# Attention probabilities transposed on VectorE and through DRAM instead of on TensorE, values one slot later

## Chip, cores, metric

One core of one Trainium2 chip. The metric is the device time of one execution in microseconds. TensorE is called PE in the rows, VectorE is DVE, ScalarE is ACT, GpSimd is POOL, and SyncE, which issues all DMAs here, is SP.

## The reference

Two sequences of 512 tokens, 512 channels, float32. One layer: attention with a sliding window of 128 and grouped queries, then a feed-forward part with a base product and a routed LoRA.

```python
x = x + attn(layernorm(x))     # 32 query heads, 8 key heads, 128 wide, rotary q and k
    allowed = (j <= i) & (j > i - 128)
    attn = softmax(where(allowed, q @ k.T * sm_scale, neg))
    out  = (attn @ v).reshape(...) @ wo
x = x + ffn(layernorm(x))
    base = x @ W_base.T + b_base
    w    = normalised max(softmax(x @ W_gate.T) - 0.125 * sigmoid(x @ W_thr + b_thr), 0)   # 8 experts
    moe  = einsum(x @ A_w (rank 16 each), w, B_w) * 2
```

## The kernel before

Products keep float32 accuracy by splitting each operand into a high and a low part and doing three single-pass products (`three`, line 451): high by high, high by low, low by high.

The attention runs over 16 units (8 key heads by 2 sequences). A unit has 4 blocks of 128 queries, and also 4 query heads; one slot of the loop (line 657) handles one block of one unit and one head of a coming unit, 64 slots and a tail of 5. Each engine has an order written out by hand, and semaphores join them; all DMAs stand in one queue on SP, in order.

In slot `s` TensorE does: `transpose_probs(s - 4)` (line 545, four 128x128 transposes at line 552, into the bank `tl`), `scores(s - 3)` (line 529; four strips, each of 32 queries by 4 heads against 160 or 128 keys, into two banks `sc`), `project_head(s + 1)` (line 518, twelve matmuls of 512 columns into a bank `pj`), in the first slots key and value items, `out_projection(s - 5)` (line 573, twelve matmuls into `ob`), and `probs_v(s - 4)` (line 555, three or six matmuls into the one bank `pv`). A block with `i > 0` needs a second triple: values of neighbouring key blocks differ, and the probabilities on the block's own keys (`own_hi`, `own_lo`) multiply the difference.

Around one block: DVE's `merge` (line 1067) folds the 160 keys of a strip onto 128 columns and takes a row minimum, from the scores banks; ACT's `exp_pair` (line 766) makes the exponentials in one or two pieces per strip (`exp_strip`, line 750; line 763) with their sums; DVE's `inverse` (line 1082); the normalisation by ACT (two strips, line 775) and POOL (two strips, line 905); the transposes; ACT's `zT_split` (line 783) makes the high part `zT_hi` from `tl`, DVE's `zT_low` (line 1090) the low part; POOL's `own_parts` (lines 913 and 916) masks both; then the values, ACT's `o_split`, DVE's `o_low` (line 1094), the output projection, and DVE's `add_out` (line 1100).

A query head is rotated by ACT's `swap` (lines 726 and 727), DVE's `q_cos` (line 1055), POOL's `q_scale` (line 899) and DVE's `q_add` (line 1064). `scores` of a unit's first block waits for the `q_add` of the unit's last head (line 533); that slot is the one with `s % 4 == 3`. `rope_sin` is a single buffer, so the next `swap` waits for the `q_add` before it.

On SP a tick issues stores of items, then weight loads (line 363, each waits for POOL to have split the weight four places earlier), key loads (line 379) and value loads (line 389, which wait for `pv_done`).

The tail (from line 657 with `s >= SLOTS`, then line 678) mixes the last blocks with the second norm (`normalise_y`, line 1102), its transposes on TensorE (line 588), `down_and_gate` (line 598), the base products (line 624, twelve matmuls each) and `lora` (line 640: one float32 product of two passes per block, line 644).

Of the kernel before, what the change touches and what calls it, by code (L numbers as in the profile page):

```python
# [39 lines left out]
TAIL = 5  # L40
# [82 lines left out]
def layer_kernel(nc, x, wq, wk, wv, wo, w_base, b_base, a_gate, b_thr, b_lora, cos_t, sin_t, band, eye, out):  # L123
    ctx = ExitStack()
    with ctx:
# [30 lines left out]
        probs = sb("probs", [P, QB, PER_GROUP, P])  # L156
# [41 lines left out]
        lora_hT = rope_sin[:, :].rearrange("p (a b) -> p a b", a=QB)  # L198
# [3 lines left out]

        def strip(at, m):


            return probs[:, at % QB, m, :]

        def two_strips(at, m):
            return probs[:, at % QB, m:m + 2, :]

        def wide_place(b):
            if b < QB:
                return probs[:, b, :, :].rearrange("p h n -> p (h n)")
            return wide[:, b - QB, :]
# [20 lines left out]
        keys_dram = nc.dram_tensor("keys", (UNITS, P, SEQ), F32, kind="Internal").ap()  # L235
        values_dram = nc.dram_tensor("values", (2 * BLOCKS, P, 2, QB, D), F32, kind="Internal").ap()
# [10 lines left out]
        down_bank = [tu_bank, sc_bank[0]]  # L247
        ffn_bank = [sc_bank[1], pv_bank, ob_bank, sc_bank[1], pv_bank, ob_bank, pj_bank[0], pj_bank[1]]
# [40 lines left out]
        zT_done = sem("zT_done")  # L289
# [26 lines left out]
        loraT_done = sem("loraT_done")  # L316
        loraT_ready = sem("loraT_ready")
        ffn_done = sem("ffn_done")
# [5 lines left out]
        LAST_R = SLOTS - BLOCKS  # L324

# [8 lines left out]

        def from_strips(bank):
            return bank[:, :].rearrange("p (m h t) -> p h m t", m=QB, h=PER_GROUP)

        def by_head(ap):
            return ap.rearrange("p (h m t) -> p h m t", h=PER_GROUP, m=QB)
# [14 lines left out]
        def _(sp):  # L354
# [25 lines left out]

            def load_values(u):
# [28 lines left out]
            for tick in range(TICKS + SLOTS):  # L410
# [6 lines left out]
                for at in weights_at(tick):  # L417
                    if at + RAW < len(WEIGHTS):
                        load_weight(at + RAW)
# [20 lines left out]
                if s == SLOTS - 1:  # L440
                    sp.wait_ge(scores_done, 2 * (SLOTS - QB))
                    sp.dma_start(bl_sb, b_lora[:, :]).then_inc(up_in, 16)
            for b in range(BLOCKS):
                sp.wait_ge(result_ready, b + 1)
                sp.dma_start(out[b], result(b)).then_inc(out_stored, 16)
# [4 lines left out]
        def _(pe):  # L450
# [94 lines left out]
            def transpose_probs(at):  # L545
                pe.wait_ge(probs_a_ready, at + 1)
                pe.wait_ge(probs_b_ready, at + 1)
                wait(pe, zT_lo_ready, at)
                if at == 0:
                    pe.wait_ge(item_taken, len(ITEMS) - 3)  # L550
                for m in range(QB):
                    mm = nc.tensor.transpose(tl_bank[:, tok(m)], strip(at, m), eye_sb[:, :])  # L552
                mm.then_inc(zT_done, 1)

            def probs_v(at):
# [4 lines left out]
                wait(pe, oT_lo_ready, at)  # L560
# [4 lines left out]
                mm = three(pv_bank[:, :], (v[:, 0, :], v[:, 1, :]), (zT_hi, zT_lo), True, i == 0)  # L565
                if i:
# [3 lines left out]
                    mm = three(pv_bank[:, :], (vd[:, 0, :], vd[:, 1, :]), (own_hi, own_lo), False, True)  # L570
# [17 lines left out]
            def transpose_y(b):  # L588
                pe.wait_ge(y_normed, b + 1)
                if b < 2:  # L590
                    pe.wait_ge(q_added, SLOTS - 1 + b)
                else:
                    pe.wait_ge(y_lo_ready, b - 1)
                for c in range(KT):
                    mm = nc.tensor.transpose(pj_bank[b % 2][:, tok(c)], normed_y(b)[:, tok(c)], eye_sb[:, :])
                mm.then_inc(yT_done, 1)

            def down_and_gate(b):
                i = b % QB
                pe.wait_ge(yT_ready, b + 1)  # L600
                if b == 0:
                    pe.wait_ge(tables_in, 16 * TABLES)
                    pe.wait_ge(item_taken, len(ITEMS))
                elif b == QB - 1:
                    pe.wait_ge(exp_done, 2 * SLOTS)
                elif b == QB:
                    pe.wait_ge(lora_scaled, 1)
                for c in range(KT):
# [5 lines left out]
            def transpose_lora(t):  # L614
                pe.wait_ge(lora_scaled, t + 1)
                if t == 0:
                    pe.wait_ge(zT_lo_ready, SLOTS)
                else:
                    pe.wait_ge(loraT_ready, 1)
                for i in range(QB):  # L620
                    mm = nc.tensor.transpose(tl_bank[:, tok(i)], lora_h[:, i, :], eye_sb[:, :])
                mm.then_inc(loraT_done, 1)

            def base(b):
                if b == 0:
                    pe.wait_ge(w_lo_ready, len(WEIGHTS))
                    pe.wait_ge(exp_done, 2 * SLOTS)
                elif b == 1:
                    pe.wait_ge(oT_lo_ready, SLOTS)
                elif b == 2:  # L630
                    pe.wait_ge(resid_added, SLOTS)
                elif b < 6:
                    pe.wait_ge(result_ready, b - 2)
                else:
                    pe.wait_ge(y_lo_ready, b + 1)
# [4 lines left out]
            def lora(b):  # L640
                if b == 0:
                    pe.wait_ge(up_in, 16)
# [14 lines left out]
            for s in range(SLOTS + TAIL):  # L657
                if s == SLOTS:
                    down_and_gate(0)
                if LAG < s <= SLOTS + LAG:  # L660
                    transpose_probs(s - LAG - 1)
# [6 lines left out]
                if SLOTS < s < SLOTS + 4:  # L668
                    down_and_gate(s - SLOTS)
                if s == SLOTS + 4:  # L670
                    base(0)
# [4 lines left out]
                if SLOTS - 2 <= s < SLOTS + 4:  # L676
# [613 lines left out]
```

## Time and profile before

| | us |
|---|---|
| median of 3 runs | 676.5 (675.44 to 676.64) |
| profiled execution, time | 676.15 |
| its span | 674.4 |
| TensorE busy | 661.1 |
| ACT, POOL, DVE busy | 406.2, 461.2, 398.3 |

The granted TensorE clock is full throughout. A row of a timeline gives the start and the duration of an instruction or of several merged ones; matmuls overlap, so the step from one start to the next (0.23 us for 512 columns) and not the record's length (0.39) is what a matmul takes from the engine. A bracket names idle time before the instruction and what ended it.

### The profile page before, as it was taken

The page shows a single profiled execution, that of the slowest core. Times are in us where ns is not written, and L with a number is a line of the kernel's source. Part 1 is how long each engine was busy: PE and PEld are TensorE (multiplying, and loading weights), DVE is VectorE, ACT ScalarE, POOL GpSimd, SP SyncE. Part 2 cuts the span into 40 slices and gives each one's busy share as a digit, 9 for nine tenths or more (in the row PEclk, how much of TensorE's full clock was granted, in tenths as well). Part 3 has the DMA queues.
Part 4 walks back from the last instruction along what each step waited for, and adds up shares of the span by engine and source line. Part 5 has one row for each costly group of instructions (what it writes and reads, how often), then busy time and mean ns, then how long its engine had stood idle before and what let it go on. Part 6 is the DMA issues. An engine that isn't in the chain of part 4 may idle for free.

```text
span 674.4 us, 10282 instructions
## 1 busy us (share of the span) xinstructions
PE 661.1 (98%) x3312; PEld 556.6 (83%) x3312; DVE 398.3 (59%) x861; ACT 406.2 (60%) x1265; POOL 461.2 (68%) x436
## 2 busy tenths in 40 slices
PE   8999999999999999999999999999999999988997
PEld 7788888888888888888888888888888888877775
DVE  6665535555556565655555565656566655678751
ACT  3446535766666676667676766666777666565410
POOL 5578834868686868686858686868797776766410
PEclk9999999999999999999999999999999999999999
DMA  7557554311121212121121202120213111000012
GB/s 268 176 179 241 192 190 158 106 48 63 48 63 47 64 48 72 54 63 59 52 79 33 79 31 79 33 79 32 94 52 105 58 49 48 20 2 1 0 48 78
DMA packets 40181, 53.79 MB, mean 80 GB/s; under 512 B 3392, under 2 KB 20544, under 8 KB 40128
## 3 DMA queue, kind: packets, MB, share of 16 engines
q1 hardware_dynamic: 40128, 53.13, 24.4%
q8 instruction: 27, 0.44, 0.3%
q14 instruction: 26, 0.21, 0.1%
HBM read 38.44 MB, written 14.68 MB: 79 GB/s over the span
## 4 chain that ended last, share of the span: by engine, by line
PE 92%; DVE 3%; POOL 2%; ACT 2%; issue 0%; POOLq 0%; DVEq 0%
PE sc L540 9%; PE pj L452 9%; PE ob L453 9%; PE ob L452 9%; PE ob L454 9%; PE pj L454 9%; PE pj L453 9%; PE pv L452 5%; PE pv L454 5%; PE pv L453 5%; PE tl L552 4%; PE tu L453 1%; PE tu L452 1%; PE tu L454 1%; PE tl L452 1%; PE tl L453 1%
## 5 line engine op out<-in xcount | busy, mean ns | idle before, releaser
L763 ACT ACTIVATE probs<-sc,row_min 128x32 f32<-128x32 f32 (+1 forms) x352 | 114.3, 342 | 67.4 <-DVE row_min L1079 67.4
L905 POOL TENSOR_TENSOR probs<-probs,inv_sum 128x256 f32<-128x256 f32 x64 | 39.3, 615 | 120.6 <-DVE inv_sum L1086 120.5
L452 PE MATMUL pj<-xT_hi,wq_hi 128*128 128x512 f32 x256 | 106.6, 416 | 0.0
L454 PE MATMUL pj<-xT_hi,wq_lo 128*128 128x512 f32 x256 | 100.2, 391 | 0.0
L453 PE MATMUL pj<-xT_lo,wq_hi 128*128 128x512 f32 x256 | 99.9, 390 | 0.0
L899 POOL TENSOR_TENSOR rope_sin<-rope_sin,sin_sb 128x512 f32<-128x512 f32 x64 | 83.3, 1302 | 23.8 <-ACT rope_sin L701 23.8
L701 ACT ACTIVATE oT<-pv 128x512 fp32r<-128x512 f32 x64 | 38.1, 596 | 99.5 <-PE pv L454 99.4
L701 ACT ACTIVATE rope_sin<-pj 64x512 f32<-64x512 f32 x128 | 76.0, 594 | 7.0 <-PE pj L454 4.8
L1055 DVE TENSOR_TENSOR pj<-pj,cos_sb 128x512 f32<-128x512 f32 x64 | 44.8, 700 | 57.4 <-ACT rope_sin L701 57.4
L452 PE MATMUL ob<-wo_hi,oT 128*128 128x512 f32 x192 | 75.2, 392 | 1.0 <-DVE oT L1094 1.0
L454 PE MATMUL ob<-wo_hi,oT 128*128 128x512 f32 x192 | 74.8, 389 | 0.0
L453 PE MATMUL ob<-wo_lo,oT 128*128 128x512 f32 x192 | 74.7, 389 | 0.0
L763 ACT ACTIVATION_READ_ACCUMULATOR probs<-sc,row_min 128x1 f32 x352 | 73.1, 208 | 0.0
L913 POOL TENSOR_TENSOR pT<-pT,own_keys 128x512 fp32r<-128x512 f32 x48 | 63.0, 1313 | 2.6 <-ACT pT L701 2.6
L916 POOL TENSOR_TENSOR pT<-pT,own_keys 128x512 fp32r<-128x512 f32 x48 | 62.2, 1295 | 0.0
L1084 DVE TENSOR_REDUCE sums<-row_sum 128x4 f32<-128x8 f32 x64 | 10.3, 162 | 84.3 <-ACT probs L763 84.3
L454 PEld LDWEIGHTS pj<-xT_hi,wq_lo 128*128 128x128 f32 x256 | 48.0, 188 | 10.9
L1079 DVE TENSOR_REDUCE row_min<-sc 128x2 f32<-128x256 f32 x128 | 54.4, 425 | 4.4
L453 PEld LDWEIGHTS pj<-xT_lo,wq_hi 128*128 128x128 f32 x256 | 48.3, 188 | 8.2
L452 PEld LDWEIGHTS pj<-xT_hi,wq_hi 128*128 128x128 f32 x256 | 48.2, 188 | 8.1
L1094 DVE TENSOR_TENSOR oT<-pv,oT 128x512 fp32r<-128x512 f32 x64 | 43.9, 686 | 18.5 <-ACT oT L701 18.3
L775 ACT ACTIVATE probs<-probs,inv_sum 128x128 f32<-128x128 f32 x128 | 44.5, 395 | 3.3 <-DVE inv_sum L1086 1.8
(238 smaller groups left out, 1604.1 us busy)
## 6 DMA issues: line engine op xcount, KB each, us to landing
raw<-in_wq SPq DMA_DIRECT2D x32, 256.0 KB, 2.6
v_sb<-values SPq DMA_DIRECT2D x32, 256.0 KB, 3.6
raw<-in_wo SPq DMA_DIRECT2D x32, 256.0 KB, 2.7
values<-pT SPq DMA_DIRECT2D x10, 512.0 KB, 4.8
keys<-k_stage SPq DMA_DIRECT2D x16, 256.0 KB, 2.5
k_sb<-keys SPq DMA_DIRECT2D x16, 256.0 KB, 3.0
values<-stage SPq DMA_DIRECT2D x6, 512.0 KB, 3.6
resid<-in_x SPq DMA_DIRECT2D x8, 256.0 KB, 5.5
```

Of the source, the lines that this page charges most:

```text
L452: nc.tensor.matmul(dst, lhs[0], rhs[0], start=start, stop=False)
L453: nc.tensor.matmul(dst, lhs[0], rhs[1], start=False, stop=False)
L454: return nc.tensor.matmul(dst, lhs[1], rhs[0], start=False, stop=stop)
L540: mm = nc.tensor.matmul(sc_bank[p][:, k * 2 * P:k * 2 * P + (P if i == 0 else SEEN)], q_place[u % 2][:, i * QB + m, :, :].rearrange("p h t ...
L701: return nc.scalar.activation(dst, src, ACT.Copy)
L763: last = nc.scalar.activation(to, of, ACT.Exp, bias=low, scale=-1.0, accum_out=row_sum[:, i, m, n:n + 1])
L775: last = nc.scalar.activation(e, e, ACT.Copy, scale=inv_sum[:, at % QB, m:m + 1])
L899: nc.gpsimd.tensor_tensor(rope_sin[:, :], rope_sin[:, :], sin_sb[:, :], ALU.mult).then_inc(q_scaled, 1)
L913: nc.gpsimd.tensor_tensor(own_hi.rearrange("p (h q) -> p h q", h=PER_GROUP), f32(zT_hi).rearrange("p (h q) -> p h q", h=PER_GROUP), keys, ...
L916: nc.gpsimd.tensor_tensor(own_lo.rearrange("p (h q) -> p h q", h=PER_GROUP), f32(zT_lo).rearrange("p (h q) -> p h q", h=PER_GROUP), keys, ...
L1055: TT(pj_bank[s % 2][:, :], pj_bank[s % 2][:, :], cos_sb[:, :], ALU.mult).then_inc(q_turned, 1)
L1079: nc.vector.tensor_reduce(row_min[:, at % QB, 2 * p:2 * p + 2], both[:, :, 0:P], AX.X, ALU.min)\
```

## The change

- TensorE no longer transposes probabilities. The probabilities of a block lie in `work[:, at % 2, :]`, 512 columns ordered as (square of 32 keys, strip, 32 keys), so strips are written with a stride. DVE's new `transpose_squares` transposes all 32x32 squares of that buffer into `squares`. SP stores `squares` to DRAM (256 KB) and, in the next tick, loads it back in four DMAs of 32 partitions each, so that partitions are keys and columns are (head, query): `zT` in SBUF. ACT's and DVE's split now read `zT` instead of a bank.
- `squares` and `zT` are single buffers: the transpose waits for the store before it, the load for the low part before it.
- Strip 2 takes two exponentials where it took one with reversed halves.
- `probs_v` is at slot `at + 5` instead of `at + 4`, the output projection at `at + 6`; it uses two banks in turn (`pv`, `tu`), so it waits for the `o_low` two blocks before. The tail has 6 slots.
- The orders on ACT, DVE, POOL and SP are rewritten. ACT: splits of transposed rows, of outputs and of weights come last in the slot, not first; the swap stands behind the normalisation except for a unit's last head. DVE: merges first, then `q_add` of the head before (except a unit's last head), `o_low`, `add_out`, `inverse`, the transpose, `q_cos`, for a last head its `q_add`, and `zT_low`. POOL: `own_parts` is two steps in two slots, the low one first. Weight loads and their low parts come a slot later.
- LoRA is done as three products of high and low parts, with `lora_copy`, `lora_low`, `up_split` and `up_low`; its transposes go to the bank `sc0`. The order of base products, down products and `y` transposes in the tail is rewritten, with `y` in one bank.
- The own-key mask on POOL is made a few ticks later.

The diff, cut to its core:

```diff
+        probs = work[:, 0:2, :].rearrange("p b (c m n) -> p b c m n", c=QB, m=QB)
+        squares = work[:, 2, :]
+        zT = work[:, 3, :]
...
+            def store_squares(at):
+                sp.wait_ge(squares_ready, at + 1)
+                sp.dma_start(squares_dram[at % 2].rearrange("p c n -> p (c n)"), squares).then_inc(squares_out, 16)
+
+            def load_squares(at):
+                sp.wait_ge(squares_out, 16 * (at + 1))
+                wait(sp, zT_lo_ready, at)
+                for c in range(QB):
+                    sp.dma_start(zT[c * STRIP:(c + 1) * STRIP, :].rearrange("n (h q) -> n h q", h=PER_GROUP),
+                                 squares_dram[at % 2][:, c, :].rearrange("(h n) q -> n h q", h=PER_GROUP)).then_inc(zT_in, 16)
...
+                if tick - TICKS > LAG:
+                    load_squares(tick - TICKS - LAG - 1)
+                split = weights_at(tick) if tick < TICKS else weights_at(tick - 1) if tick > TICKS else []
...
+                if s >= LAG:
+                    store_squares(s - LAG)
...
-                if LAG < s <= SLOTS + LAG:
-                    transpose_probs(s - LAG - 1)
...
-                if s >= 5:
-                    out_projection(s - 5)
-                if 4 <= s < SLOTS + 4:
-                    probs_v(s - 4)
+                if 5 <= s < SLOTS + 5:
+                    probs_v(s - 5)
+                if s == SLOTS + 1:
+                    base(0)
+                if s == SLOTS + 2:
+                    base(1)
...
+                if s >= 6:
+                    out_projection(s - 6)
...
-                elif m == 2:
-                    parts = [(dst.rearrange("p (a n) -> p a n", a=2)[:, ::-1, :], src.rearrange("p (a n) -> p a n", a=2))]
                 else:
+                    parts = [(dst[:, m:QB, :], src[:, 0:QB - m, :]), (dst[:, 0:m, :], src[:, QB - m:QB, :])]
...
+            def transpose_squares(at):
+                dve.wait_ge(probs_a_ready, at + 1)
+                dve.wait_ge(probs_b_ready, at + 1)
+                wait(dve, squares_out, 16 * at)
+                nc.vector.transpose(squares, work[:, at % 2, :]).then_inc(squares_ready, 1)
...
             def zT_low(at):
                 dve.wait_ge(zT_hi_ready, at + 1)
-                TT(by_head(zT_lo), from_strips(tl_bank), by_head(f32(zT_hi)), ALU.subtract).then_inc(zT_lo_ready, 1)
+                TT(zT_lo, zT, f32(zT_hi), ALU.subtract).then_inc(zT_lo_ready, 1)
...
-                nc.tensor.matmul(ffn_bank[b][:, :], lora_hT[:, b % QB, :], bl_sb, start=False,
-                                 stop=True).then_inc(ffn_done, 1)
+                three(ffn_bank[b][:, :], (hT_hi[:, tok(b % QB)], hT_lo[:, tok(b % QB)]), (up_hi, up_lo), False, True)
```

## Rows read from the trace of the kernel before

**Rows 1.** Page, part 1: busy time, share of the span, instructions.
```profile
PE 661.1 (98%) x3312; PEld 556.6 (83%) x3312; DVE 398.3 (59%) x861; ACT 406.2 (60%) x1265; POOL 461.2 (68%) x436
```

**Rows 2.** Page, part 4: chain that ended last, by engine, by line.
```profile
PE 92%; DVE 3%; POOL 2%; ACT 2%; issue 0%; POOLq 0%; DVEq 0%
...
PE sc L540 9%; PE pj L452 9%; PE ob L453 9%; PE ob L452 9%; PE ob L454 9%; PE pj L454 9%; PE pj L453 9%; PE pv L452 5%; PE pv L454 5%; PE pv L453 5%; PE tl L552 4%; PE tu L453 1%; PE tu L452 1%; PE tu L454 1%; PE tl L452 1%; PE tl L453 1%
```

**Rows 3.** Chain in order of time: start us, us, what.
```profile
357.38 0.44 PE tl L552 x4
...
366.20 0.89 PE sc L540 x8
...
398.77 0.89 PE sc L540 x8
...
607.93 2.00 ACT probs L763 x12
...
615.59 2.00 ACT probs L763 x12
...
649.60 0.86 PE sc L644 x2
```

**Rows 4.** Timeline, TensorE, one slot: start, us, line, operation, [idle before].
```profile
348.87 0.60 PE L552 MATMUL tl<-eye_sb,probs 128*128 128x128 f32 x4
...
349.30 1.25 PE L540 MATMUL sc<-k_sb,rot 128*128 128x160 f32 x8
...
352.91 0.39 PE L454 MATMUL pj<-xT_hi,wq_lo 128*128 128x512 f32 x1
...
355.86 0.39 PE L452 MATMUL pv<-pT,v_sb 128*128 128x512 f32 x1
...
357.66 1.25 PE L540 MATMUL sc<-k_sb,rot 128*128 128x160 f32 x8
```

**Rows 5.** Timeline, DVE, the same slot.
```profile
351.02 0.22 DVE L1075 COPY_PREDICATED sc<-in_strip,sc 128x64 f32<-128x64 int32 x1
...
354.98 0.70 DVE L1055 TENSOR_TENSOR pj<-pj,cos_sb 128x512 f32<-128x512 f32 x1 [0.85 <-ACT rope_sin L701]
```

**Rows 6.** Timeline, ACT, the same slot.
```profile
349.56 0.59 ACT L701 ACTIVATE pT<-tl 128x512 fp32r<-128x512 f32 x1
...
351.74 0.37 ACT L763 ACTIVATE probs<-sc,row_min 128x128 f32<-128x128 f32 x1 [1.06 <-DVE row_min L1079]
...
352.09 0.33 ACT L763 ACTIVATE probs<-sc,row_min 128x96 f32<-128x96 f32 x1
...
353.75 1.20 ACT L701 ACTIVATE rope_sin<-pj 64x512 f32<-64x512 f32 x2
...
354.98 0.69 ACT L775 ACTIVATE probs<-probs,inv_sum 128x128 f32<-128x128 f32 x2
```

**Rows 7.** Timeline, POOL, the same slot.
```profile
354.22 0.61 POOL L905 TENSOR_TENSOR probs<-probs,inv_sum 128x256 f32<-128x256 f32 x1 [0.98 <-DVE inv_sum L1086]
...
355.03 1.29 POOL L899 TENSOR_TENSOR rope_sin<-rope_sin,sin_sb 128x512 f32<-128x512 f32 x1 [0.20 <-ACT rope_sin L701]
```

**Rows 8.** Timeline, DVE and POOL, items stage: two SBUF inputs on both.
```profile
66.32 1.28 DVE L1051 TENSOR_TENSOR k_stage<-rot 128x512 f32<-128x512 f32 x1
...
67.02 1.74 POOL L877 TENSOR_TENSOR wo_lo<-raw,wo_hi 128x512 fp32r<-128x512 f32 x1
```

**Rows 9.** Line 1019: duration ns min/median/max, first and last start.
```profile
L1019 DVE TENSOR_SCALAR wide<-resid,moments,rstd x4: 516/536/555, 17.7 to 21.0; 128x512 f32<-128x512 f32 x4
```

**Rows 10.** DMA issues (KB each, us to landing); line 426's own answer.
```profile
keys<-k_stage SPq DMA_DIRECT2D x16, 256.0 KB, 2.5
...
L426 SPq DMA_DIRECT2D above<-in_band x4: 423/430/720, 51.6 to 54.8; - x4
...
DMA to landing us min/median/max: 1.8/2.0/2.1
```

More of the change, by code:

```diff
@@ L416, in _ @@
                         store_item(n)
-                for at in weights_at(tick):
+                if tick - TICKS > LAG:
+                    load_squares(tick - TICKS - LAG - 1)
+                split = weights_at(tick) if tick < TICKS else weights_at(tick - 1) if tick > TICKS else []
+                for at in split:
                     if at + RAW < len(WEIGHTS):
@@ L442, in _ @@
                     sp.dma_start(bl_sb, b_lora[:, :]).then_inc(up_in, 16)
+                if s >= LAG:
+                    store_squares(s - LAG)
+            for at in range(SLOTS - LAG, SLOTS):
+                load_squares(at - 1)
+                store_squares(at)
+            load_squares(SLOTS - 1)
             for b in range(BLOCKS):
@@ L543, in scores @@
                     mm.then_inc(scores_done, 1)
[L545 to L553, printed above, removed]
             def probs_v(at):
@@ L559, in probs_v @@
                 v = v_sb[:, w % 2, :, max(i - 1, 0), :]
-                wait(pe, oT_lo_ready, at)
+                wait(pe, oT_lo_ready, at if at >= LAST_TWO else at - 1)
                 if at == 0:
@@ L615, in transpose_lora @@
                 pe.wait_ge(lora_scaled, t + 1)
[L616 to L619, printed above, removed]
                 for i in range(QB):
-                    mm = nc.tensor.transpose(tl_bank[:, tok(i)], lora_h[:, i, :], eye_sb[:, :])
+                    mm = nc.tensor.transpose(sc_bank[0][:, tok(i)], lora_h[:, i, :], eye_sb[:, :])
                 mm.then_inc(loraT_done, 1)
@@ L855, in _ @@
                     exp_pair(s - LAG, 1)
-                if s + 1 < SLOTS:
+                if s + 1 < SLOTS and last_head(s + 1):
                     swap(s + 1)
@@ L859, in _ @@
                     normalise(s - LAG)
+                if s + 1 < SLOTS and not last_head(s + 1):
+                    swap(s + 1)
+                if LAG < s <= SLOTS + LAG:
+                    zT_split(s - LAG - 1)
+                if 5 <= s < SLOTS + 5:
+                    o_split(s - 5)
+                for at in weights_at(TICKS + s):
+                    weight_split(at)
+                if s % PER_GROUP == 0 and 0 < s <= SLOTS:
+                    vd_split(s // PER_GROUP - 1)
+            up_split()
+            gate_exp(0)
             y_split(6)
+            lora_copy(0)
             y_split(7)
-            lora_copy(0)
             gate_exp(1)
@@ L1209, in _ @@
                     merge(s - LAG, 1)
-                if LAG <= s < SLOTS + LAG:
-                    inverse(s - LAG)
-                if s + 1 < SLOTS:
-                    q_cos(s + 1)
+                if 0 < s < SLOTS and not last_head(s):
+                    q_add(s)
+                if 6 <= s <= SLOTS:
+                    o_low(s - 6)
+                if 7 <= s < SLOTS - 1:
+                    add_out(s - 7)
+                if s - 7 >= LAST_R:
+                    dve.wait_ge(resid_added, s - 6)
+                    block_moments(s - 7 - LAST_R)
                 if s:
```

240 lines of the change are left out of this document (133 added, 107 removed).

## The prediction

> **What bounds the kernel now.** I read the page's busy shares first: TensorE is busy 98% of the 674.4 us span [rows 1]. A busy share alone proves little, so next the chain that ended last: TensorE makes up 92% of it, and the transposes at line 552 alone 4% [rows 2]. Then the chain in order of time: one unit (four slots) lasts 398.77 - 366.20 = 32.57 us [rows 3]. Then TensorE's timeline through a slot [rows 4]: from 349.30 to 357.66, 8.36 us, one matmul follows the other without an idle mark. So in the 64 slots of the attention loop the end is set by how much TensorE has to issue, and what leaves it shortens the slot until something else is late. The reader is to see where each other engine stands in that same slot, which gives the slack [rows 5 to 7].
>
> **Removed from TensorE.** The four transposes of a slot take 0.43 to 0.44 us (348.87 to 349.30; 0.44 in the chain) [rows 3, 4]. 64 x 0.436 = 27.9 us. The slot above becomes 7.92 us, the unit 32.57 - 1.74 = 30.83, provided that nothing else becomes late. LoRA: one two-pass product per block took 0.86 [rows 3]; three single-pass products cost three issue steps of 0.227 (352.91 to 355.86 are thirteen [rows 4]; twelve make 2.73), 0.68. Eight blocks give back 1.4 us. The split of the weights and of the transposed rows lands on ACT, POOL and DVE while TensorE works on base products, so I cost it at nothing; uncovered it would be two or three operations of 0.6 to 1.3 us.
>
> **Added, with prices.**
> - DVE transpose of 128x512. No row shows one. Nearest from below: a one-input operation from SBUF to SBUF, 0.54 [rows 9]; from above: an operation with two SBUF inputs beside a busy POOL, 1.28 [rows 8]. I take 0.69, what the other 512-wide operations with one element a step take (cosine product 0.70 [rows 5]), and keep both ends.
> - The low part of the transposed rows now has both inputs in SBUF. The row for that beside a busy POOL is 1.28 against 0.70, and POOL's own operation stretches to 1.74 from 1.29 [rows 5, 7, 8]. POOL's masked copy starts at the same signal, so I take 1.28 and 1.74.
> - The exponentials of strip 2 become two pieces. A 128-wide piece with its sum takes 0.35 (351.74 to 352.09 [rows 6]), so two halves at most 0.70: between 0 and 0.35 more, I take 0.25. The group becomes 2.01 + 0.25 = 2.26.
> - The detour through DRAM. Store of 256 KB: nearest row 2.5 to landing [rows 10]. Load: four DMAs of 64 KB into 32 partitions each in 512-byte runs, exactly the shape of the load at line 426: 0.43 to issue, 2.0 to land [rows 10]. 2.5 + 3 x 0.43 + 2.0 + about 0.2 of handing over = 6.0 us; 9 if the store waits behind 512 KB of values.
> - SP. It now sits in two more waits per slot. Behind the load's wait stand the weight load, keys, values and the next store; behind the store's wait only the next slot's entries. The weight loads have three other buffers, so a slot's delay there reaches nobody. The values' load waits for the products of the same slot and ends some 0.3 us before the store wants to issue.
>
> **Does the ring of the other engines fit?** From merge to merge on DVE, in an ordinary slot: merge to first exponential 0.72 [rows 5, 6], exponentials 2.26, to the inverse 0.47 (353.75 to 354.22 [rows 6, 7]), ACT's normalisation 0.69, swap 1.23, cosine product 0.70, low part 1.28: 7.35 us. The DVE transpose hides behind the swap. Slots are 7.92 or, with three value products fewer, 7.24; over two slots this fits. The ring of the squares spans two slots (merge at slot s, values of an earlier block before it): 6.0 + 0.59 high part [rows 6] + 1.28 + 0.72 + 2.26 + 0.47 + 0.69 + 0.69 = 12.7 us, plus 1.23 where the swap stands ahead, against 15.4. Cover: the round trip may grow from 6.0 to about 8.1 before TensorE waits.
>
> **Where it does not quite fit.** In the slot ahead of each unit the last head must be rotated before the next scores. Counted from the slot's start: head projected 4.0 (352.91 + 0.39 - 349.30 [rows 4]), swap 1.23, normalisation 0.69 (now behind the swap on ACT), transpose 0.69, cosine product 0.70, addition 0.69, handing over 0.2: 8.2 us against 7.92. TensorE stalls 0.3 us a unit, 14 units, 4.2 us. With a transpose of 1.28 it is 0.9 a unit, 12.6 us.
>
> **Ramp and tail.** Values one slot later leave one slot without its value and output products (six steps, 1.36, and 2.73: 4.1 us) early on. Slot 5 then holds scores, a head and three value steps, 4.5 us, while the ring of DVE and ACT keeps its 7.4: 2.9 us idle, and the late ring pushes the rotation of the next last head by about 2 more: 4.9 us. The same work reappears in the tail. There slots were 7.66 us (607.93 to 615.59 [rows 3]), paced by DVE and ACT with about 7.0 us of TensorE work, so transposes taken from the last four save nothing by themselves; but base products of 2.73 us now fill such gaps. For the last block the detour (6.0 for 0.44) comes before its values, partly under these products. I count a gain of 1.5 us in the tail, between a loss of 5 and a gain of 4.
>
> **Sum** against the profiled execution (span 674.4, time 676.15, 0.35 us under the median 676.5): -27.9 - 1.4 + 4.9 - 1.5 + 4.2 = -21.7, so 654.5 us. The bounds: without stalls, with a better tail, 646; with the dear transpose (8.4 more) and a tail 5 worse, 668.
>
> **A rule weighed.** Rows first: DVE's two-input operation and POOL's next to it both ran, each stretched to 1.28 and 1.74 [rows 8]. The Trainium skill, "SBUF — State Buffer", section "Who interferes with whom", says that the loser of the shared port pair fully blocks for a whole instruction. The stretch on both sides does not look like that. By the rule, the first rival below would hold.
>
> **Rivals.**
> 1. DVE's low part waits for a whole POOL operation, 1.30, and then runs 0.69: 2.0 instead of 1.28. The ring becomes 8.1, 8.1, 9.3 and, with the short exponentials, 7.4: 32.9 us a unit, above TensorE's. 14 x (32.9 - 31.1) = 25 us more: about 680. Against it stand the rows above. 4%. ("Who interferes with whom" is the section that would give it.)
> 2. **The other side: the round trip through DRAM becomes the bound.** Place: TensorE's value products, starved through the high part on ACT, behind which the next exponentials queue. It decides from 8.1 us on; each further us adds 0.5 us a slot, some 30 us in 60 slots, so at 8.85 us all is eaten, and at 9.5 us the time is about 695. For it: a store and a load in series, 512-byte runs. Against: the twin of the load lands in 2.0, and the DMA engines have room once the weights' first stretch is over. 12%.
> 3. The rotation of the last head is longer than counted (transpose at 1.28, or POOL late with the sine product, so that 0.9 us is lost per unit): 654.5 + 8.4 = 663. 18%.
> 4. The slot doesn't shrink at all, since ACT or DVE, in order and now fuller, takes TensorE's place at the old pace: 674 to 678. Their rings above say 7.35 of 7.7. 4%.
>
> **How the numbers follow.** The forecast (TensorE still the bound, a small stall per unit, 646 to 661) has 62%. Rivals 1 to 4 have 4, 12, 18 and 4%. The range 646 to 668 holds the forecast and rival 3, 8 in 10. Within 0.2% (1.4 us, about what a measurement of this kernel can tell from no change) lies most of rival 4: 3%. Slower: rivals 1 and 2 less the mild end of 2, 15%. Faster: the forecast, rival 3 and that mild end with what is left of rival 4, 82%.
>
> **What would show it.** Right: no line 552; slot starts 7.9 us apart, four of them 31.1; one idle mark ahead of the first scores of each unit, released by DVE's addition, near 0.3 us; a transpose near 0.69; squares landed within 6 to 7 us of the transpose; DVE's low part near 1.28. Wrong: ACT's high part waiting for the DMA in most slots (rival 2), DVE's low part at 2 us (rival 1), or an idle mark of 0.9 us per unit (rival 3).

## The result and the profile after

The changed kernel takes 658.69 us (median of 4 runs, 657.77 to 659.87), the kernel before beside it 676.53: a ratio of 0.9748 [0.9728, 0.9767]. The forecast was 654.5 in a range of 646 to 668; the gain is 17.8 us where 21.7 were forecast. The profiled execution took 659.87, with a span of 658.1.

The page of the changed kernel: busy times, then the shares of the chain that ended last, then three of its costliest groups (times run, busy us, mean ns of one | idle before it and what ended it):

```profile
PE 638.4 (97%) x3064; PEld 532.5 (81%) x3064; DVE 463.0 (70%) x927; ACT 418.6 (64%) x1362; POOL 477.2 (73%) x437
...
PE 52%; DVE 18%; ACT 12%; DMA 7%; POOL 5%; issue 4%; SPq 2%; ACTq 0%; DVEq 0%; POOLq 0%
...
L1137 DVE STREAM_TRANSPOSE work<-work 128x512 f32<-128x512 f32 x64 | 45.5, 711 | 60.8 <-ACT work L801 54.9
...
L945 POOL TENSOR_TENSOR pT<-pT,own_keys 128x512 fp32r<-128x512 f32 x48 | 75.9, 1582 | 3.4 <-ACT pT L728 3.4
L1141 DVE TENSOR_TENSOR pT<-work,pT 128x512 fp32r<-128x512 f32 x64 | 73.3, 1145 | 7.0 <-ACT pT L728 7.0
```

TensorE's busy time fell by 22.7 us [rows 1], the span by 16.3, and TensorE's share of the chain from 92% [rows 2] to 52%: the other engines now take part in the end. TensorE's timeline says where. It shows the first scores of units (the counterpart of [rows 3]): two that bound an ordinary unit, with the last matmul before the second, then two that bound the unit that stands out.

```profile
325.49 1.16 PE L576 MATMUL sc<-k_sb,rot 128*128 128x128 f32 x8 [0.17 <-DVE rot L1109]
...
356.10 0.39 PE L490 MATMUL ob<-wv_hi,oT 128*128 128x512 f32 x1
356.66 1.16 PE L576 MATMUL sc<-k_sb,q_even 128*128 128x128 f32 x8 [0.18 <-DVE q_even L1109]
...
481.88 1.16 PE L576 MATMUL sc<-k_sb,q_even 128*128 128x128 f32 x8 [0.18 <-DVE q_even L1109]
...
515.33 1.16 PE L576 MATMUL sc<-k_sb,rot 128*128 128x128 f32 x8 [1.68 <-DVE rot L1109]
```

An ordinary unit lasts 356.66 - 325.49 = 31.17 us (forecast 31.1), with one idle mark, ended by DVE's addition for the last head, as forecast. The mark is 0.18 us; by the starts TensorE loses 0.33, since the step from 356.10 to 356.66 is 0.56 where 0.23 is usual. One unit lasts 33.45, from 481.88 to 515.33. The same moments on DVE, ACT and POOL show why the addition is late:

```profile
354.58 0.71 DVE L1137 STREAM_TRANSPOSE work<-work 128x512 f32<-128x512 f32 x1 [1.57 <-ACT work L801]
355.22 0.67 DVE L1100 TENSOR_TENSOR pj<-pj,cos_sb 128x512 f32<-128x512 f32 x1
355.92 0.69 DVE L1109 TENSOR_TENSOR q_even<-pj,rope_sin 128x512 f32<-128x512 f32 x1
```

```profile
352.63 1.20 ACT L728 ACTIVATE rope_sin<-pj 64x512 f32<-64x512 f32 x2
353.85 0.69 ACT L801 ACTIVATE work<-work,inv_sum 128x128 f32<-128x128 f32 x2
```

```profile
353.94 1.29 POOL L932 TENSOR_TENSOR rope_sin<-rope_sin,sin_sb 128x512 f32<-128x512 f32 x1
```

The swap is done at 353.83, POOL's sine product at 355.23. DVE, though, idles 1.57 us for ACT's normalisation, transposes, and only then multiplies with the cosines: the transpose stands between the swap and the rotation that waits for it.

The same span by stretches (us, busy time of each engine, granted clock, DMA share): the ramp's end and the tail of the changed kernel. TensorE's two idle marks in the ramp stand first.

```profile
129.71 0.47 PE L488 MATMUL tu<-pT,v_sb 128*128 128x512 f32 x1 [1.36 <-DVE pT L1141]
...
132.08 0.76 PE L488 MATMUL tu<-pT,vd_sb 128*128 128x512 f32 x1 [1.43 <-POOL pT L951]
```

```profile
131.00:138.40 7.40, 6.32 (x16) 5.00 (x17) 3.89 (x8) 4.83 (x17) 6.54 (x7) 0.54 0.32 103
...
577.72:658.10 80.38, 72.50 (x373) 59.51 (x373) 55.85 (x127) 28.06 (x91) 36.09 (x40) 0.99 0.18 61
```

And the tail of the kernel before, from the same point:

```profile
595.23:674.40 79.17, 70.61 (x359) 56.45 (x359) 48.08 (x115) 25.36 (x83) 29.87 (x36) 1.00 0.08 28
```

After two idle stretches in the ramp (1.36 us before 129.71 and 1.43 before 132.08) the granted clock is near 0.5, the lower of the two levels (1.2 GHz), until 138. The tail is 1.2 us longer than before: it lost transposes and LoRA passes, and took over the value and output products that the ramp lost (4.1 us by the prediction's count).

### The profile page after: what moved, and what is told of

It is laid out like the page before. It is cut to its first block, busy times and chain, and to the rows that moved or that the text cites. A ratio compares the mean times of both kernels' runs of the same rounds, so it can differ in the third digit from the quotient of the medians.

```text
span 658.1 us, 10333 instructions
## 1 busy us (share of the span) xinstructions
PE 638.4 (97%) x3064; PEld 532.5 (81%) x3064; DVE 463.0 (70%) x927; ACT 418.6 (64%) x1362; POOL 477.2 (73%) x437
## 4 chain that ended last, share of the span: by engine, by line
PE 52%; DVE 18%; ACT 12%; DMA 7%; POOL 5%; issue 4%; SPq 2%; ACTq 0%; DVEq 0%; POOLq 0%
ACT work L789 5%; PE sc L576 5%; DMA squares_moved<-work 5%; PE ob L488 5%; PE ob L489 5%; PE ob L490 5%; PE pj L490 4%; PE pj L488 4%; PE pj L489 4%; ACT rope_sin L728 4%; DVE pT L1141 3%; PE tu L488 2%; PE tu L490 2%; PE tu L489 2%; DVE pj L1100 2%
## 5 line engine op out<-in xcount | busy, mean ns | idle before, releaser
L789 ACT ACTIVATE work<-sc,row_min 128x128 f32<-128x128 f32 (+3 forms) x400 | 125.6, 333 | 101.7 <-DVE row_min L1124 101.7
L1137 DVE STREAM_TRANSPOSE work<-work 128x512 f32<-128x512 f32 x64 | 45.5, 711 | 60.8 <-ACT work L801 54.9
L789 ACT ACTIVATION_READ_ACCUMULATOR work<-sc,row_min 128x1 f32 x400 | 83.8, 210 | 0.0
L938 POOL TENSOR_TENSOR work<-work,inv_sum 128x256 f32<-128x256 f32 x64 | 39.2, 613 | 59.0 <-DVE inv_sum L1131 59.0
L945 POOL TENSOR_TENSOR pT<-pT,own_keys 128x512 fp32r<-128x512 f32 x48 | 75.9, 1582 | 3.4 <-ACT pT L728 3.4
L1141 DVE TENSOR_TENSOR pT<-work,pT 128x512 fp32r<-128x512 f32 x64 | 73.3, 1145 | 7.0 <-ACT pT L728 7.0
L488 PE MATMUL ob<-wo_hi,oT 128*128 128x512 f32 x192 | 76.1, 396 | 0.4 <-DVE oT L1145 0.4
L490 PE MATMUL ob<-wo_hi,oT 128*128 128x512 f32 x192 | 75.5, 393 | 0.0
L951 POOL TENSOR_TENSOR pT<-pT,own_keys 128x512 fp32r<-128x512 f32 x48 | 61.8, 1288 | 12.0 <-DVE pT L1141 12.0
L801 ACT ACTIVATE work<-work,inv_sum 128x128 f32<-128x128 f32 x128 | 44.5, 395 | 25.6 <-DVE inv_sum L1131 25.2
L490 PEld LDWEIGHTS pj<-xT_hi,wq_lo 128*128 128x128 f32 x256 | 48.0, 188 | 10.3
L910 POOL TENSOR_TENSOR wo_lo<-raw,wo_hi 128x512 fp32r<-128x512 f32 x32 | 44.1, 1379 | 5.4 <-ACT wo_hi L728 5.4
```

Of the source, the lines that this page charges most:

```text
L488: nc.tensor.matmul(dst, lhs[0], rhs[0], start=start, stop=False)
L490: return nc.tensor.matmul(dst, lhs[1], rhs[0], start=False, stop=stop)
L789: last = nc.scalar.activation(to, of, ACT.Exp, bias=low, scale=-1.0, accum_out=row_sum[:, i, m, n:n + 1])
L945: nc.gpsimd.tensor_tensor(own_hi.rearrange("p (h q) -> p h q", h=PER_GROUP), f32(zT_hi).rearrange("p (h q) -> p h q", h=PER_GROUP), own_ke ...
L951: nc.gpsimd.tensor_tensor(own_lo.rearrange("p (h q) -> p h q", h=PER_GROUP), f32(zT_lo).rearrange("p (h q) -> p h q", h=PER_GROUP), own_ke ...
L1137: nc.vector.transpose(squares, work[:, at % 2, :]).then_inc(squares_ready, 1)
```

## The experiments

All medians, with the kernel before beside them (675.23, 675.24 and 675.06 in the three groups of four). The last column is the difference to the first row, 657.54, which was measured in the first group:

| run | us | ratio to before | against the changed kernel, us |
|---|---|---|---|
| changed kernel again | 657.54 | 0.9737 [0.9724, 0.9750] | 0 |
| rotation first | 652.35 | 0.9652 [0.9639, 0.9665] | -5.2 |
| weights spread | 657.51 | 0.9739 [0.9725, 0.9753] | 0.0 |
| ramp kept warm | 657.49 | 0.9734 [0.9721, 0.9748] | 0.0 |
| transpose twice | 669.41 | 0.9914 [0.9899, 0.9929] | +11.9 |
| transposes back on TensorE | 677.49 | 1.0030 [1.0017, 1.0042] | +20.0 |
| one extra store | 713.78 | 1.0566 [1.0541, 1.0590] | +56 |
| two extra stores | 830.15 | 1.2318 [1.2274, 1.2362] | +173 |
| one load | 657.16 | 0.9730 [0.9717, 0.9743] | -0.4 |
| LoRA as one product | 659.02 | 0.9759 [0.9745, 0.9772] | +1.5 |
| rotation first, weights late | 650.67 | 0.9633 [0.9616, 0.9651] | -6.9 |
| four edits | 648.70 | 0.9602 [0.9589, 0.9615] | -8.8 |

**The changed kernel again.**

> The changed kernel once more, on the same chip as the three edits of it that run beside it, so that differences of a few microseconds can be read. Expected: the ratio to the kernel before that was measured first, 0.9748, within 0.002; about 659 us.

0.9737: it repeats. Its profiled execution differs in two places from the first: the stretch from 131.0 to 138.4 had a mean granted clock of 0.77 instead of 0.54, and the long unit lasted 32.72 instead of 33.45. How far the clock falls and how long the long unit is are thus different from one execution to the next, the stall of each unit is not (31.2 in both).

**Transposes back on TensorE**: is issue their price?

```diff
+                if 5 <= s < SLOTS:
...
+                    for m in range(QB):
+                        nc.tensor.transpose(tl_bank[:, tok(m)], eye_sb[:, :], eye_sb[:, :])
```

> TensorE again issues four 128-column transposes in each of the slots 5 to 63, as the kernel before does, but of a constant matrix into a bank that nobody reads; all the rest is the changed kernel, nothing is left out. My theory: their price is their issue, 0.436 us in 59 slots, 25.7 us, of which the stalls that the changed kernel has before each unit (0.35 us, 14 units) swallow about 5: 20 to 23 us over the changed kernel, 678 to 681. Rival: the other engines set the pace of the changed kernel's slots and the transposes fit into TensorE's gaps: 0 to 5 us.

+20.0, at the lower end of what my theory gave, and with all of the other engines' new order kept. The first scores that bound an ordinary unit of this run and, in a slot between them, what follows the transposes:

```profile
333.19 1.05 PE L576 MATMUL sc<-k_sb,rot 128*128 128x128 f32 x8
...
336.82 0.60 PE L695 MATMUL tl<-eye_sb 128*128 128x128 f32 x4
337.18 0.48 PE L488 MATMUL pv<-pT,v_sb 128*128 128x512 f32 x1
337.49 0.40 PE L489 MATMUL pv<-pT,v_sb 128*128 128x512 f32 x1
...
365.89 1.05 PE L576 MATMUL sc<-k_sb,q_even 128*128 128x128 f32 x8
```

The unit is 32.70 us without an idle mark: TensorE alone sets the pace again, as in [rows 3]. Four transposes take 0.36, and the matmul behind them keeps the next waiting 0.31 instead of 0.23: 0.44 in all, which is the price I had read.

**Transpose twice**: who pays for DVE's part?

```diff
+                chain(nc.vector.transpose(squares, work[:, at % 2, :]))
                 nc.vector.transpose(squares, work[:, at % 2, :]).then_inc(squares_ready, 1)
```

> VectorE transposes each block's probabilities twice, the second time over the first result; nothing is left out. This adds about 0.7 us to VectorE in each of 64 slots. My theory: in three slots of four VectorE waits at that place anyway (0.5 to 0.8 us ahead of the cosine product, 0.7 ahead of the merge), and only the slot ahead of each unit pays the whole 0.7: unit 31.2 to 31.9, with some more in the tail 10 to 14 us over the changed kernel, 668 to 672. Rival: every slot pays, since VectorE, ScalarE and POOL set the pace in a ring: 64 x 0.7 = 45 us, about 702. Rival two: TensorE alone sets the pace everywhere: 0 to 1 us.

+11.9. Ordinary units take 31.95 instead of 31.19, so 0.76 per unit and not per slot, and the only idle mark of such a unit is still the one ahead of its first scores (0.93): in three slots of four the work is free, in the fourth it lies on the path. The profiled executions are 12.7 us apart: 10.3 of it lie in the 14 units, 1.6 in the tail, the rest in the ramp.

**Rotation first**: the stall itself.

```diff
+                if s + 1 < SLOTS and last_head(s + 1):
+                    q_cos(s + 1)
                 if LAG <= s < SLOTS + LAG:
                     transpose_squares(s - LAG)
-                if s + 1 < SLOTS:
+                if s + 1 < SLOTS and not last_head(s + 1):
                     q_cos(s + 1)
```

> In the slot ahead of each unit VectorE multiplies the last head with the cosines before it transposes the probabilities; so far it does so after. Nothing is left out. My theory: the stall of some 0.35 us that stands before the first scores of each unit is paid because the DVE transpose (0.7 us) lies in the way of the rotation of the last head; cosine product and ScalarE's normalisation then run at the same time, the addition starts 0.65 us earlier, when POOL's sine product has just ended, and 14 units give back 14 x 0.33 = 4.6 us: 654 to 655 us. Rival: POOL's sine product or the normalisation is as late as the transpose, and no more than 1 us comes back. Rival two: the transpose, and with it the way through DRAM, is then late by as much, and the time grows.

-5.2. DVE and TensorE in the slot that was shown above:

```profile
350.10 0.70 DVE L1100 TENSOR_TENSOR pj<-pj,cos_sb 128x512 f32<-128x512 f32 x1 [0.85 <-ACT rope_sin L728]
350.81 0.71 DVE L1137 STREAM_TRANSPOSE work<-work 128x512 f32<-128x512 f32 x1
351.55 0.69 DVE L1109 TENSOR_TENSOR q_even<-pj,rope_sin 128x512 f32<-128x512 f32 x1
```

```profile
321.82 1.05 PE L576 MATMUL sc<-k_sb,rot 128*128 128x128 f32 x8
...
352.55 0.72 PE L576 MATMUL sc<-k_sb,q_even 128*128 128x128 f32 x5
```

The cosine product runs where DVE idled for the normalisation. The mark is gone and the unit is 30.73 us, 0.46 less. My 0.33 left out that the scores behind a stall start slower (0.92 us to the next product, 356.66 to 357.58, instead of 0.81). The long unit, however, is still there, at 33.95: it has another cause.

**Weights spread, and weights late**: the long unit. In the unit before 515 the changed kernel splits two weights in some slots. SP's rows there:

```profile
487.71 0.33 SPq L397 DMA_DIRECT2D squares_moved<-work  x1
493.07 1.74 SPq L404 DMA_DIRECT2D work<-squares_moved  x4
494.85 0.43 SPq L377 DMA_DIRECT2D raw<-in_w_base  x1
495.33 0.43 SPq L377 DMA_DIRECT2D raw<-in_wq  x1
495.93 0.93 SPq L415 DMA_DIRECT2D v_sb<-values  x2
496.90 0.50 SPq L397 DMA_DIRECT2D squares_moved<-work  x1
502.71 1.75 SPq L404 DMA_DIRECT2D work<-squares_moved  x4
```

The loads wait for the store to land, 5.4 us after 487.71 and 5.8 after 496.90, where 2.4 is the median: the store at 496.90 stands behind a megabyte (two weights, two pieces of values). POOL makes two weights' low parts in some of these slots, one behind the other (492.01 and 493.26, 509.78 and 511.04). A late landing alone is not enough: the store at 183.72 landed after 5.43, and its unit lasted 31.27.

```diff
-        if g == KV_HEADS - 2 and f in (0, 2, 3, 5):
-            add = add + [("wb", (0, 2, 3, 5).index(f))]
+        if f == 7 and 2 <= g < 6:
+            add = add + [("wb", g - 2)]
```

> The four pieces of the base weights are split one at a time in the eighth slots of groups 2 to 5, and no longer four times within six slots of group 6, where other weights are split as well. Nothing is left out. My theory: one unit of the changed kernel, near 500 us, lasts 33.4 us and the others 31.2 because POOL has two weights' low parts in some of its slots beside the masked copies; with the pieces spread, no unit stands out and 2 us come back: 656.5 to 657. Rival: the long unit comes from the DMA of these weights or from something that only falls there; it stays long, and the time does not move by more than 0.5 us.

No unit stands out any more, but the time is the same: four units are longer than 31.20 by 0.15 to 0.60 us, 1.6 together, three of them units into which such a piece went; the long unit's excess in the run beside it was 1.52. The expectation had the place right and the gain wrong. The cost only moved, which fits that in this kernel the last head's rotation has no slack in any unit. So the same weights were moved again, with the rotation first, three of them to slots that split no other weight and one to the last slot of group 5:

```diff
+        if g == KV_HEADS - 3 and f == 7:
+            add = add + [("wb", 0)]
+        if g == KV_HEADS - 1 and 4 <= f < 7:
+            add = add + [("wb", f - 3)]
...
```

> The cosine product ahead of the transpose in the last head's slot, and the four pieces of the base weights split in the slots of the last group that have no other weight to split (one of them one slot ahead of group 6). Nothing is left out. With the rotation first all units but one lasted 30.73 us, and that one 33.95. My theory: the long unit is long because these weights' loads hold up the squares' store on the DMA queue and their low parts hold up POOL in the same slots; without both it is as long as the others, 3.2 us less than with the rotation first alone: 649 on that chip, ratio 0.9605. Rival: they hold up the same things wherever they stand, and the base products of the tail now wait for them too: no gain, or a loss.

In the profiled execution every unit lasts 30.7 to 31.0 us, and this execution takes 649.2, as expected. The median is 650.67, only 1.7 below the rotation alone, and the two intervals overlap: how much comes back is not settled by them. In the two profiled executions the 14 units take 430.8 instead of 433.6 us. Which half of the cause, DMA or POOL, weighs more was not tried.

**Ramp kept warm.**

```diff
+                if at == 1:
+                    pe.wait_ge(item_taken, len(ITEMS) - 3)
+                    junk(6)
...
+                    if at == 1:
+                        junk(6)
                     pe.wait_ge(own_ready, upper_before(at + 1))
```

> In the slot in which the second block's values are made TensorE runs twelve extra 128-column matmuls into a bank that nobody needs yet: six ahead of the wait for the transposed rows, six ahead of the wait for the masked copies. Nothing is left out. My theory: the two idle stretches there (1.4 us each) are what the granted clock of 0.50 of some 7 us right behind them follows; with work in their place it stays at 1.0, and the 3 us that are lost to slow matmuls, less what the next engines would have had TensorE wait for anyway, come back: 1 to 3 us, 656 to 658. Rival: the engines behind (VectorE and ScalarE filling their ring) set the pace of these slots and TensorE's clock was hidden: within 0.5 us of the changed kernel. Rival two: the clock falls in spite of it.

The clock stays: 1.00 from 131.0 to 138.4, and the scores of slot 7 start at 136.43 instead of 137.07 in the run beside it. The time does not move. The rival's number came out, but not for its reason: the ramp gave 0.6 us, and in this execution one later unit lost 0.8 (31.96, with a stall of 0.72) and the tail 0.5 (80.8 against 80.3), while the long unit was 0.5 shorter (32.18 against 32.72). Whether these follow from the edit or differ from one execution to the next anyway is not shown.

**One and two extra stores**: how long may the way through DRAM be?

```diff
+                sp.dma_start(squares_extra[at % 2].rearrange("p c n -> p (c n)"), squares).then_inc(squares_first, 16)
+
+            def load_squares(at):
+
+                sp.wait_ge(squares_first, 16 * (at + 1))
                 sp.dma_start(squares_dram[at % 2].rearrange("p c n -> p (c n)"), squares).then_inc(squares_out, 16)
-
-            def load_squares(at):
-
                 sp.wait_ge(squares_out, 16 * (at + 1))
```

> The squares are stored to DRAM twice, one store after the other, before they are loaded: the way there and back grows by one landing, about 2.4 us, from 5.7 to 8.1, and SyncE waits as long in front of what it issues next. Nothing is left out. My theory (cover up to about 8.1 us): 0 to 15 us over the changed kernel, 658 to 673. Rival: the round trip already sets the end in the ordinary slot, since the chain of waits shows DMA with 6 or 7%: half of each added us is paid in each of some 60 slots, 60 x 1.2 = 72 us, about 730.

> As the run with one extra store, with two extra stores one after the other: the way grows by about 4.8 us to 10.5. Nothing is left out. My theory: 2.4 us are beyond the cover, half of them paid in each of some 60 slots: 50 to 75 us over the run with one extra store's own loss, 710 to 745. Rival: the way through DRAM has far more cover than the 2 us I worked out, or a late block costs once and not in each slot: under 20 us, below 680.

+56 and +173. Both theories fell on the amount, and the first run's rival gave too much (72). The chain that ended last, with one extra store (start, us, what; the second to fourth load left out):

```profile
277.28 3.29 DMA squares_extra<-work
280.58 2.00 DMA squares_moved<-work
282.59 0.32 SPq L408
...
284.38 0.43 SPq L379
284.81 0.05 issue
284.91 0.38 SPq L395
285.33 3.55 DMA squares_extra<-work
288.89 1.99 DMA squares_moved<-work
```

No other engine stands in it for three slots; TensorE's granted clock, 0.98 to 0.99 in these executions and 0.93 to 0.95 with two extra stores, is off the chain there. SP waits for the store, issues four loads, a weight and keys, issues the next store, and waits again: a round of 285.33 - 277.28 = 8.05 us, and 8.9 in the next slot, which holds values. That round of SP is longer than a slot of 7.8 (31.2 / 4), so what is added beyond it is paid in full in each slot: 56 us are 0.9 in each of 60, and the second extra store's 116 are 1.9 each, about a landing (its ordinary round is 10.06, from 306.04 to 316.10). I had worked out the ring of the data, over two slots; SP's own ring, over one, closes earlier. In the changed kernel as it is, a slot with values already comes near:

```profile
307.57 0.93 SPq L415 DMA_DIRECT2D v_sb<-values  x2
308.55 0.50 SPq L397 DMA_DIRECT2D squares_moved<-work  x1
313.49 1.75 SPq L404 DMA_DIRECT2D work<-squares_moved  x4
315.28 0.43 SPq L377 DMA_DIRECT2D raw<-in_wo  x1
315.75 0.43 SPq L397 DMA_DIRECT2D squares_moved<-work  x1
```

Store to store, that is 7.2 us: the store lands after 4.9, behind the two pieces of values (after 3.1 to 5.4 in the slots like it).

**One load**: is anything of it paid already?

```diff
-                for c in range(QB):
-                    sp.dma_start(zT[c * STRIP:(c + 1) * STRIP, :].rearrange("n (h q) -> n h q", h=PER_GROUP),
-                                 squares_dram[at % 2][:, c, :].rearrange("(h n) q -> n h q", h=PER_GROUP)).then_inc(zT_in, 16)
+                sp.dma_start(zT, squares_dram[at % 2].rearrange("p c n -> p (c n)")).then_inc(zT_in, 16)
...
-                act.wait_ge(zT_in, 16 * QB * (at + 1))
+                act.wait_ge(zT_in, 16 * (at + 1))
```

> The squares come back from DRAM with one load of 256 KB in the order in which they were stored, and no longer with four of 64 KB that put them into rows of keys: the arrangement by keys is left out. The way there and back, and SyncE's own round of a slot, are 1.3 us shorter (three issues of 0.43). My theory: neither sets the end in the changed kernel outside the one long unit: 0 to 2 us less than the changed kernel, 656 to 658. Rival: the way through DRAM is already paid in the slots, as its loss of 56 us for one extra store suggests; then about 1.3 us come back in many slots, 15 to 40 us less.

-0.4, within the uncertainty; units of 31.20 as before. SP's issues are 1.4 us shorter (0.32 instead of 1.74), the way from the store's issue to the last landing 0.8 in the median (5.4 instead of 6.3). So the 7% of DMA in the chain on the page are no loss that a shorter way gives back: the changed kernel stands inside the edge, by less than one more landing.

**LoRA as one product.**

```diff
...
-                three(ffn_bank[b][:, :], (hT_hi[:, tok(b % QB)], hT_lo[:, tok(b % QB)]), (up_hi, up_lo), False, True)                    .then_inc(ffn_done, 1)
+                nc.tensor.matmul(ffn_bank[b][:, :], lora_hT[:, b % QB, :], bl_sb, start=False,
+                                 stop=True).then_inc(ffn_done, 1)
...
```

> LoRA's second product runs again as one product of full precision per block, and its transposed rows and weights are no longer split; the rest is the changed kernel, nothing is left out. My theory: the three single-pass products of the change save TensorE 8 x 0.18 us, and the splits are hidden: 1.4 us slower than the changed kernel, 659. Rival: the splits on ScalarE, POOL and VectorE stand in the way of the last blocks, and their absence gives the 1.4 back: within 0.4 us. Rival two: they cost more than the products save, and the time falls.

+1.5: the term of 1.4 as it was read from [rows 3, 4]. The intervals of the two ratios touch; the tails of the profiled executions, 81.55 against 80.30, say the same.

**Four edits.** The edit of the tail, beside the three above (the products named in it leave their old places):

```diff
...
+                if s == SLOTS + 2:
+                    probs_v(s - 5, lambda: base(1))
+                elif s == SLOTS + 3:
+                    probs_v(s - 5, lambda: (down_and_gate(0), down_and_gate(1)))
...
```

> The two edits before, the twelve extra matmuls of the ramp, and in the tail one block's base products and two blocks' down projections set between the two halves of the values' product, where TensorE waits for POOL's masked copy (1.5 us and 0.3 us). Nothing is left out. My theory: 649 less 0.6 for the ramp, since nothing later swallows it any more, less 1.8 for the tail: 646.5, ratio 0.957. Rival: in the tail VectorE and ScalarE set the pace, the wait only moves: 648.5. Rival two: the extra matmuls of the ramp cost what they save.

648.70, ratio 0.9602 [0.9589, 0.9615], faster than both kernels. The expected 646.5 was missed by 2.2, and the rival's 648.5 came out, though the wait in the tail did not only move. Against the run before it (two edits: rotation first, weights late) the tail is 647.2 - 567.62 = 79.6 us instead of 80.8, 1.2 of the 1.8, and the 14 units take 431.7 instead of 430.8. The clock was 0.999 or 1.000 in all five executions, and the times lie within 1.3 us; without the extra matmuls, with two edits, two executions at 0.999 and 1.000 took 649.2 and 649.7, two at 0.995 took 651.6 and 651.8. That fits the clock's fall costing 2 us in an execution that has it, once nothing later swallows them; nine executions, of kernels that differ in the tail as well, do not prove it.

## Why the forecast held, and where it missed

By place, profiled execution against the terms of the sum:

| stretch | forecast | first profile | second profile |
|---|---|---|---|
| start to the scores of slot 7 | 138.0 - 1.7 + 4.9 - 4.1 = 137.1 | 138.4 | 137.1 |
| 14 units | 457.2 - 24.4 + 4.2 = 437.0 | 439.4 | 438.3 |
| tail | 79.2 + 4.1 - 1.8 - 1.4 - 1.5 = 78.6 | 80.4 | 80.3 |

(1.7, 24.4 and 1.8 are the transposes that left; 4.1 is the work that went from the ramp to the tail.) The misses add up to 5.5 and 3.0 us; the profiled times, 659.87 and 657.46, were 5.4 and 3.0 over 654.5.

- **Transposes, -27.9.** Held. Put back in 59 slots they cost 20.0: 59 x 0.44 = 26, less the 6.4 of stalls that they swallow.
- **The stall ahead of a unit, 0.3.** The mechanism was right (DVE's addition, the transpose in its way), and the chain of links came out as counted: 8.23 (348.43, the slot's first scores, to 356.66) where 8.2 stood, against 7.90 of TensorE's work. The size was short, as the slower scores behind the stall were left out: 31.19 - 30.73 = 0.46 per unit, 6.4 us instead of 4.2. The unit without it is a little shorter than I took: 30.73 instead of 30.83. I had written the chain down link by link, and with it that the transpose stands ahead of the cosine product; the next question, whether it had to, is worth 5.2 us.
- **Missing from the sum: the long unit**, 1.5 to 2.3 us. I had listed the weights' loads on SP only as something that waits, not as something that the squares' store waits for; "9 if the store waits behind 512 KB of values" stood beside the 6.0, not in the sum.
- **The DRAM way, 6.0.** Its size held: from the store's issue to the last load's landing 6.3 us in the median of the 64 blocks, 5.3 in the slot from 324.15 (landed at 329.43), 9.1 at most. Its cover failed: "the round trip may grow from 6.0 to about 8.1" and "each further us adds 0.5 us a slot". One extra store, 5.4 us in two landings instead of 2.4, cost 56 us, since SP's round closes first and over one slot: the prediction listed SP's waits and put them at nothing. Rival 2 was nearer than its 12% said, and its price too low.
- **Ramp, 4.9.** The number came out in the second profile (137.07 against 138.0 - 1.7 - 4.1 = 132.2) and was 6.2 in the first; the parts came out only in part. The idle marks add up to 3.6 where 2.9 were counted, and the late rotation, counted at about 2, shows no mark. Slower matmuls at the lower granted clock, which no row of before shows, stand in its place and move the ramp by 1.3 from one execution to the next. With the clock kept, the rotation's mark is there (0.81) and the loss is 4.2. So the 4.9 is partly luck.
- **Tail, -1.5.** Missed by 1.8. The idle marks shrank as counted, 5.4 to 4.0 us. The rest lies in no idle mark: TensorE's busy time is 1.9 higher where the moved work less the removed gives 0.9, and small breaks between different products make up the remainder. No run took that apart.
- **LoRA, -1.4.** Held (1.5).
- **Exponentials, 2.26 for the group.** 2.23 (342.67 to 344.90).
- **DVE's transpose, 0.69.** 0.711, between 0.698 and 0.715 in all 64 cases, 50 beside a POOL operation and 14 without. The Trainium skill, "SBUF — State Buffer", section "Who interferes with whom", says that a DVE instruction with at most one SBUF input, outside the 2-port modes, doesn't contend with GpSimd; the trace agrees.
- **DVE's low part, 1.28, read as a stretch of both engines.** The size was near (mean 1.145), the reading wrong, so that the size came by luck. One case, POOL and DVE of the changed kernel:

```profile
347.91 1.28 POOL L932 TENSOR_TENSOR rope_sin<-rope_sin,sin_sb 128x512 f32<-128x512 f32 x1
349.14 1.76 POOL L945 TENSOR_TENSOR pT<-pT,own_keys 128x512 fp32r<-128x512 f32 x1
```

```profile
347.95 1.79 DVE L1141 TENSOR_TENSOR pT<-work,pT 128x512 fp32r<-128x512 f32 x1
...
356.53 0.68 DVE L1141 TENSOR_TENSOR pT<-work,pT 128x512 fp32r<-128x512 f32 x1
```

POOL's sine product, which started first, takes its usual 1.28 and ends at 349.19. DVE's subtraction ends 0.55 later, and POOL's next operation 1.16 after that. With nothing beside it DVE takes 0.68. Of the 64 subtractions 47 began while POOL was at work on an operation; 46 of them ended 0.54 to 0.56 us after that operation, whether they had begun 0.13 or 1.24 us ahead of its end. The other one began 0.07 ahead of it and took 0.69. Fourteen had no POOL operation beside them (0.68), and three began just ahead of one (0.69, POOL 1.80). That is no sharing of bandwidth: the later one waits, then runs. The Trainium skill, "SBUF — State Buffer", section "Who interferes with whom", calls the shared port pair an exclusive lock and says that a DVE instruction with two SBUF inputs contends with a GpSimd instruction that reads SBUF; the trace agrees with both. My sentence against the lock misread [rows 8]: there, too, POOL's operation before it ended at 67.06, and DVE's 1.28 ended 0.54 later, at 67.60.

```profile
65.76 1.30 POOL L889 TENSOR_TENSOR rot<-rot,sin_sb 128x512 f32<-128x512 f32 x1 [0.21 <-ACT rot L735]
```

So rival 1's mechanism was the true one; its time of 680 was not, since it let DVE wait a whole operation. DVE waits for the rest of one, mostly 0.55 or 1.1 us. This adds 73.3 - 64 x 0.68 = 30 us to DVE, nearly all beside TensorE's work: with the rotation first, ordinary units run without an idle mark in spite of it. In the changed kernel these subtractions stand in the chain that ended last, with 3% of the span; but the last head's swap begins 0.22 us after that head's last matmul where the subtraction ahead of it took 1.79 (352.41 to 352.63) and also where it took 1.12 (321.24 to 321.46), so no cost of the wait shows there either.

## What to carry to other kernels

When work is taken from the bounding engine, list for the engines that take it over which of their slots has a deadline, and put the new operation behind what the bounding engine waits for there; three of four slots here cost nothing, and one line's place in the fourth 5.2 us. An issuing engine that waits for a transfer in order has a ring of its own: store landing, loads, everything else that it issues in a slot; work it out beside the ring of the data, with the landing that a store has behind the largest transfers of its queue. A duration in a profile can hold a wait: before two slow neighbours are called contention by sharing, compare the ends, not the lengths.

## What the runs showed of the hardware that was not expected

DVE's subtraction with two SBUF inputs ends 0.54 to 0.56 us after the POOL operation that it met, independent of how long they overlapped (0.13 to 1.24 us, 46 cases). A store of 256 KB lands after 2.0 us with nothing issued just ahead of it on the queue; right behind the two pieces of values (512 KB) it took 3.1 to 5.4, and 5.8 behind 1 MB. After two idle stretches of 1.4 us in the ramp TensorE was granted 0.54 of its clock over 7.4 us in one execution, 0.77 in another of the same kernel, and 1.00 in that of rotation first, weights late, whose gaps there were 1.40 and 1.45 us.
